# Matmuls that repeat existing ones into an unread half bank, in the two input phases of a macaron block kernel

## The chip, the cores and the metric

The kernel runs on all 8 cores of one Trainium2 chip. Every core works alone on two of the 16 sequences; the cores share nothing but memory bandwidth. The metric is the time of one execution in device microseconds, which is that of the slowest core. TensorE (PE) multiplies, VectorE (DVE) and ScalarE (ACT) do the elementwise work, and GpSimd (POOL) and SyncE (SP) mostly issue DMAs.

## The reference

The input is 16 sequences of 4096 tokens with 1024 channels. In short:

```python
x = x + 0.5 * ffn(layernorm(x))
x = x + attn(layernorm(x))
x = x + 0.5 * ffn(layernorm(x))

def ffn(x):                      # Win [1024, 64], W1, b1, W2 [64, 16], Wout [64, 1024]
    s = x @ Win + bin_
    h = relu(s[..., None] * W1 + b1)          # 16 inner units for each of 64 channels
    g = einsum('btmh,mh->btm', h, W2) + b2
    return g @ Wout + bout

def attn(x):                     # additive attention, 16 heads of 64
    q = x @ Wq + bq
    k = x @ Wk + bk
    q_w = softmax((q @ Wqa + bqa) / 8, axis=tokens)
    pooled_q = sum over tokens of q_w * q
    qk = k * pooled_q
    k_w = softmax((qk @ Wka + bka) / 8, axis=tokens)
    pooled_k = sum over tokens of k_w * qk
    return (pooled_k * q) @ Wt + bt + q
```

## The kernel before, in words

Each core runs three phases for each of its two sequences (`si` is 0 and 1). Phase A reads the input and does the first FFN, phase B pools the attention and folds its weights into one matrix, phase C applies that matrix, does the second FFN and writes the output. The change touches phase A alone.

Phase A works on 8 tiles of 512 tokens, as a pipeline over a counter `k` that is written out by hand: every engine has its own program, in fixed order, and semaphores join them. In round `k` TensorE does, in this order: the row of reciprocal deviations of tile `k-4` (L404); the projection of tile `k` onto the 64 FFN channels and the score columns, 32 matmuls of 66 or 82 columns (L422); the transposes that bring the scaled FFN input of tile `k-1` to channels by tokens (L362, in `ffn_in`, into the lower half of bank `pb[6]`); for the first sequence alone the 32 transposes of the next input tile (L385, in `turn`); four small matmuls for tile `k-2` (L436); the sum over the inner units of tile `k-1` (L373, in `ffn_sum`); and for tile `k-2` the eight half blocks of the FFN output (L447), which write banks `pb[0]` and `pb[1]` in turn.

In `ffn_sum` DVE makes the 16 inner units of a tile one after the other (L755), each 256 columns of 128 channels, in a ring of 12 buffers. TensorE waits for each unit and accumulates it over a diagonal of weights into the lower half of `pb[7]`. ScalarE brings the sum out (L1140, L1142) into `gte_s`, the left operand of L447 two rounds on.

The eight half blocks of L447 are added to the tokens by DVE (L848). A bank can be written again when DVE has added its half block: from the third half block on, TensorE waits for the addition two before. When a block of 128 tokens is whole, ScalarE squares and sums it (L1110). From that sum follow the deviation of the tile (DVE L788, ACT L1115, L1118, L1160), its row (ACT L1165), and then, next in ScalarE's order, the FFN input of the next tile, `sT_s` (ACT L1126), without which DVE can start no inner unit.

The upper half of `pb[6]`, columns 256 to 511, is read by nothing while phase A runs.

Of the kernel before, what the change touches and what calls it, by code (L numbers as in the profile page):

```python
# [19 lines left out]
FI = 16  # L20
# [9 lines left out]
NHS = 12  # L30
# [9 lines left out]
def build_in(nseq, stk):  # L40
# [31 lines left out]
    def sbt(name, shape, dt=F32):  # L72
        return stk.enter_context(nc.sbuf_tensor(name, list(shape), dt))
# [7 lines left out]
    gte_s = sbt("gte_s", [97, SEQ], BF16)  # L81
# [3 lines left out]
    w2d_s = sbt("w2d_s", [128, FI, 128], BF16)  # L85
    wx_s = sbt("wx_s", [97, D + NA], BF16)
# [45 lines left out]
    h_s = hbuf_s[:].bitcast(BF16).rearrange("p (h n) -> p h n", n=256)  # L132
# [6 lines left out]
    pb = [stk.enter_context(nc.psum_tensor("pb%d" % i, [128, 512], F32)) for i in range(8)]  # L139
# [29 lines left out]
    def fidx(si, phase, t):  # L169
        return si * 2 * NT + phase * NT + t  # L170
# [4 lines left out]
    def blk(b):  # L175
        return slice(b * 128, (b + 1) * 128)

    def half(v):
        return slice(v * 512, (v + 1) * 512)
# [127 lines left out]
    def tensor_program(e):  # L307
# [3 lines left out]
        for c in range(NCH):  # L311
            mm = e.matmul(pb[0][:, 0:FM], onesf_s[:], winf_s[:, c, :],
                          start=(c == 0), stop=(c == NCH - 1))
# [44 lines left out]
        def ffn_in(f):  # L358
            e.wait_ge(S["v_st"], f + 1)
            e.wait_ge(S["s_sT"], f)  # L360
            for b in range(2):
                mm = e.matmul(pb[6][:, blk(b)], st_s[:, f % 2, b].rearrange("p h n -> p (h n)"),  # L362
                              eyeb_s[:], start=True, stop=True)
            mm.then_inc(S["p_tr"], 1)

        def ffn_sum(f):
            e.wait_ge(S["s_g"], 2 * f)
            for h in range(FI):
                if (f, h) in s_unit:
                    e.wait_ge(S["s_h"], s_unit[f, h])  # L370
                else:
                    e.wait_ge(S["v_h"], v_unit[f, h])
                e.matmul(pb[7][:, 0:256], w2d_s[:, h, :], h_s[:, (FI * f + h) % NHS, :],  # L373
                         start=(h == 0), stop=(h == FI - 1)).then_inc(S["p_dg"], 1)

        def turn(t):
            e.wait_ge(S["ld_xN%d" % t], 16)
            if t == 0:
                e.wait_ge(S["v_wmz"], 2)
            for b in range(4):  # L380
                n = 2 * t + b // 2
                if n > 0:
                    e.wait_ge(S["v_xt" if b % 2 else "s_xt"], n)
                for c in range(NCH):
                    mm = e.transpose(turned[b % 2][:, blk(c)], xN_s[:, 4 * t + b, blk(c)],  # L385
                                     eyeb_s[:])
                mm.then_inc(S["p_xt"], 1)

        def phase_a(si):
            if si == 0:  # L390
                turn(0)
            if si > 0:
                e.wait_ge(S["v_x3"], 8 * NT * si)
                e.wait_ge(S["v_ext"], 8 * NT * si)
            for k in range(NT + 4):
                if 0 <= k - 4:
                    t = k - 4
                    q = si * NT + t
                    e.wait_ge(S["s_ri"], q + 1)
                    if q > 0:  # L400
                        e.wait_ge(S["s_rr"], q)
                    e.wait_ge(S["v_xw"], 2 * (si * NT + min(k - 2, NT)))
                    for b in range(4):
                        mm = e.matmul(pb[5][96:97, blk(b)], rib_s[:, 4 * t + b:4 * t + b + 1],  # L404
                                      eyeb_s[:], start=True, stop=True)
                    mm.then_inc(S["p_rr"], 1)
                if k < NT:
                    q = si * NT + k
                    if si > 0:
                        e.wait_ge(S["ld_xT%d" % k], 16 * si)  # L410
                    else:
                        e.wait_ge(S["s_xt"], 2 * (k + 1))
                        e.wait_ge(S["v_xt"], 2 * (k + 1))
                    e.wait_ge(S["v_pj"], 2 * q)
                    ncol = NX if si == 0 and k < early else NA
                    if q == 0:
                        e.wait_ge(S["v_win"], 1)
                    if k > 0:
                        e.wait_ge(S["v_st"], fidx(si, 0, k))
                    for b in range(4):  # L420
                        for c in range(NCH):
                            mm = e.matmul(pb[4][:, b * NA:b * NA + ncol], xT_s[:, k, c, blk(b)],  # L422
                                          wa_s[:, c, 0:ncol], start=(c == 0),
                                          stop=(c == NCH - 1))
                    mm.then_inc(S["p_pj"], 1)
                if 0 <= k - 1 < NT:
                    ffn_in(fidx(si, 0, k - 1))
                if si == 0 and k + 1 < NT:
                    turn(k + 1)
                if 0 <= k - 2 < NT:  # L430
                    t = k - 2
                    e.wait_ge(S["s_g"], 2 * (fidx(si, 0, t) + 1))
                    if t >= 2:
                        e.wait_ge(S["s_rr"], si * NT + t - 1)
                    for b in range(4):
                        mm = e.matmul(pb[5][:, b * NA:(b + 1) * NA], gte_s[0:65, blk(4 * t + b)],  # L436
                                      wx_s[0:65, D:D + NA], start=True, stop=True)
                    mm.then_inc(S["p_wg1"], 1)
                if 0 <= k - 1 < NT:
                    ffn_sum(fidx(si, 0, k - 1))  # L440
                if 0 <= k - 2 < NT:
                    t = k - 2
                    for u in range(8):
                        n = 8 * (si * NT + t) + u
                        if 8 * t + u >= 2:
                            e.wait_ge(S["v_x1"], n - 1)
                        e.matmul(pb[u % 2][:], gte_s[0:65, blk(4 * t + u // 2)],  # L447
                                 wx_s[0:65, half(u % 2)], start=True, stop=True).then_inc(
                            S["p_x1"], 1)
                if si == 0 and k == early - 1:  # L450
                    score_weights()
                if si == 0 and k == 6:
                    e.wait_ge(S["ld_wtT"], 16)
                    e.wait_ge(S["v_x1"], 8 * (k - 1))
                    for j in range(NCH):
                        for c in range(NCH):
                            mm = e.matmul(pb[j // 4][:, (j % 4) * NX:(j % 4 + 1) * NX],
                                          r1_s[:, c, blk(j)], wa_s[:, c, 0:NX],
                                          start=(c == 0), stop=(c == NCH - 1))
                    mm.then_inc(S["p_y0"], 1)  # L460
                    e.wait_ge(S["v_y0"], 2)
# [151 lines left out]
        def phase_c(si):  # L613
            for k in range(NT + 2):
                if k < NT:
                    products(si, k, 0)
                if 0 <= k - 2:
                    outputs(si, k - 2, 1)
                if 0 <= k - 1 < NT:
                    ffn_in(fidx(si, 1, k - 1))  # L620
                if k < NT:
                    products(si, k, 1)
                if 0 <= k - 2:
                    outputs(si, k - 2, 2)
                if k < NT:
                    products(si, k, 2)
                if 0 <= k - 2:
                    outputs(si, k - 2, 3)
                if 0 <= k - 1 < NT:
                    ffn_sum(fidx(si, 1, k - 1))  # L630
                if k < NT:
                    products(si, k, 3)
                if 0 <= k - 1 < NT:
                    outputs(si, k - 1, 0)

        for si in range(nseq):
            phase_a(si)
            phase_b(si)
            phase_c(si)
# [674 lines left out]
```

## Time and profile before

| | us |
|---|---|
| median of 3 runs | 988.13 (986.61 to 989.24) |
| profiled execution, its own time | 987.93 |
| its span on the slowest core (core 0) | 986.4 |
| spans of the other cores | 976.1 to 984.5 |

The profile is one execution. A tile or stage is found in it by the line numbers above. Busy shares are shares of the span of core 0: PE 74%, DVE 55%, ACT 38%. The granted clock of TensorE is a share of 2.4 GHz: 1.00 is 2.4 GHz and 0.50 is 1.2 GHz, and a value between them is a stretch that had both. Its mean over the span is 0.807 on core 0 and 0.806 to 0.814 on the cores.

### The profile page before, as it was taken

What the parts mean: (1) busy time and instruction counts of PE and PEld (TensorE: products, weight loads), DVE (VectorE), ACT (ScalarE), POOL (GpSimd) and SP (SyncE); (2) the same over time, 40 slices, a digit from 0 to 9 for tenths busy, and PEclk for the clock granted to TensorE, in tenths of its full rate; (3) what the DMA queues carried; (4) which work ended last, traced back from release to release, by engine and by line L of the source; (5) the groups of instructions that cost most, each with busy time, mean ns of one, the idle gap of its engine ahead of it and who ended that gap; (6) DMA issues with size and microseconds to landing.
All of it is one profiled execution on the core that took longest, in us unless ns stands there. A gap on an engine that the chain in (4) does not pass through costs nothing.

```text
span 986.4 us, 16616 instructions; the slowest of 8 cores (976.1 to 986.4 us)
## 1 busy us (share of the span) xinstructions
PE 728.0 (74%) x5262; PEld 364.4 (37%) x5262; DVE 541.6 (55%) x1471; ACT 370.3 (38%) x739; POOL 29.9 (3%) x41
## 2 busy tenths in 40 slices
PE   1367787545469989999975777645449999999995
PEld 1344354114234444444432333213324444444441
DVE  3556766642332356666674778753241246666666
ACT  1747875520001233333335878450001123333332
POOL 1100000000000000000000100000000000000000
PEclk9978677555669999999985765655559999999995
DMA  8999402806200506999999890002500001222224
GB/s 219 136 202 170 75 1 27 134 13 121 51 1 1 86 23 116 179 180 177 177 189 218 129 155 1 1 0 35 137 1 1 1 1 65 98 96 86 86 86 171
DMA packets 37449, 89.91 MB, mean 91 GB/s; under 512 B 3506, under 2 KB 11954, under 8 KB 36724
## 3 DMA queue, kind: packets, MB, share of 16 engines
q0 software_dynamic: 25632, 44.34, 31.3%
q1 hardware_dynamic: 11732, 44.50, 12.5%
q8 instruction: 46, 0.75, 0.3%
q14 instruction: 39, 0.32, 0.1%
HBM read 97.51 MB, written 35.65 MB: 135 GB/s over the span
## 4 chain that ended last, share of the span: by engine, by line
PE 61%; DVE 18%; issue 9%; ACT 7%; DMA 4%; DVEq 1%; ACTq 0%; POOL 0%; POOLq 0%; SPq 0%
PE pb L594 23%; PE pb L373 8%; PE pb L559 6%; DVE xN_s L848 6%; ACT junk_s L1110 3%; PE pb L610 3%; PE pb L601 3%; PE pb L447 3%; DMA wxt_s<-woutT_l 3%; PE pb L479 2%; DVE hbuf_s L755 2%; DVE r_s L1059 2%; PE pb L597 2%; PE pb L537 1%; PE pb L504 1%
## 5 line engine op out<-in xcount | busy, mean ns | idle before, releaser
L594 PE MATMUL pb<-m_s,xT_s 128*128 128x512 bf16 x1024 | 256.2, 378 | 1.2 <-DVE mg_s L995 1.2
L1110 ACT ACTIVATE junk_s<-xN_s 128x1024 bf16<-128x1024 bf16 x192 | 202.7, 1055 | 130.7 <-DVE xN_s L1005 93.3
L1005 DVE SCALAR_TENSOR_TENSOR xN_s<-pb,stat_r,xN_s 128x512 bf16<-128x512 f32 x128 | 96.0, 750 | 140.9 <-PE pb L601 140.9
L594 PEld LDWEIGHTS pb<-m_s,xT_s 128*128 128x128 bf16 x1024 | 95.5, 97 | 120.1 <-issue 11.5
L373 PE MATMUL pb<-hbuf_s,w2d_s 128*128 128x256 bf16 x512 | 111.9, 308 | 33.1 <-DVE hbuf_s L755 33.0
L755 DVE TENSOR_SCALAR hbuf_s<-sT_s,inner_s,nb_s 128x256 bf16<-128x256 bf16 x448 | 119.1, 343 | 7.7 <-ACT sT_s L1126 7.7
L597 PE MATMUL pb<-m_s,xT_s 128*128 128x66 bf16 x512 | 99.0, 193 | 0.0
L848 DVE TENSOR_TENSOR xN_s<-pb,xN_s 128x512 bf16<-128x512 f32 x128 | 83.2, 687 | 12.9 <-PE pb L447 10.0
L1059 DVE TENSOR_TENSOR r_s<-pb,xN_s 128x512 f32<-128x512 f32 x128 | 81.6, 682 | 9.9 <-PE pb L610 6.8
L373 PEld LDWEIGHTS pb<-hbuf_s,w2d_s 128*128 128x128 bf16 x512 | 49.9, 99 | 97.1 <-issue 90.9
L447 PE MATMUL pb<-wx_s,gte_s 65*128 65x512 bf16 x128 | 63.9, 522 | 27.6 <-DVE xN_s L848 26.9
L1134 ACT ACTIVATE hbuf_s<-sT_s,inner_s 128x256 bf16<-128x256 bf16 x64 | 33.2, 589 | 126.5 <-PE pb L373 126.5
L559 PE MATMUL pb<-r_s 128*128 128x512 bf16 (+1 forms) x384 | 63.9, 330 | 14.4 <-DVE r_s L984 14.4
L597 PEld LDWEIGHTS pb<-m_s,xT_s 128*128 128x128 bf16 x512 | 49.3, 96 | 7.7
L1196 ACT ACTIVATE m_s<-pb 128x512 bf16<-128x512 f32 (+1 forms) x24 | 11.4, 473 | 105.5 <-PE pb L559 105.5
L601 PE MATMUL pb<-mg_s,gte_s 97*128 97x512 bf16 x128 | 48.4, 378 | 0.0
L559 PEld LDWEIGHTS pb<-r_s 128*128 128x128 bf16 x384 | 29.7, 99 | 48.5 <-issue 20.5
L610 PE MATMUL pb<-wx_s,go_s 64*128 64x512 bf16 x128 | 42.8, 424 | 4.3 <-ACT go_s L1142 2.6
L385 PE MATMUL pb<-eyeb_s,xN_s 128*128 128x128 bf16 x256 | 23.6, 263 | 30.1 <-DVE eyeb_s L662 16.3
L422 PE MATMUL pb<-wa_s,xT_s 128*128 128x82 bf16 (+1 forms) x512 | 35.7, 261 | 12.2 <-DVE st_s L835 4.3
L990 DVE CAST m_s<-pb 128x512 bf16<-128x512 f32 (+1 forms) x24 | 12.9, 537 | 52.4 <-PE pb L559 52.4
L1190 ACT ACTIVATE xs_s<-xs_s 128x512 f32<-128x512 f32 x4 | 2.5, 635 | 99.2 <-DVE xs_s L891 99.2
(186 smaller groups left out, 697.3 us busy)
## 6 DMA issues: line engine op xcount, KB each, us to landing
out<-r_s SPq DMA_DIRECT2D x64, 512.0 KB, 3.3
xN_s<-xN POOLq DMA_DIRECT2D x16, 1024.0 KB, 22.6
xT_s<-xT POOLq DMA_DIRECT2D x8, 1024.0 KB, 17.0
r_s<-wqT_l SPq DMA_DIRECT2D x1, 4096.0 KB, 18.5
r_s<-wkT_l POOLq DMA_DIRECT2D x2, 2048.0 KB, 29.1
r_s<-wq_l POOLq DMA_DIRECT2D x2, 2048.0 KB, 17.8
m_s<-wk_l POOLq DMA_DIRECT2D x2, 2048.0 KB, 17.3
r_s<-wt_l POOLq DMA_DIRECT2D x2, 2048.0 KB, 23.5
```

The source lines that it names most:

```text
L373: e.matmul(pb[7][:, 0:256], w2d_s[:, h, :], h_s[:, (FI * f + h) % NHS, :], start=(h == 0), stop=(h == FI - 1)).then_inc(S["p_dg"], 1)
L447: e.matmul(pb[u % 2][:], gte_s[0:65, blk(4 * t + u // 2)], wx_s[0:65, half(u % 2)], start=True, stop=True).then_inc(S["p_x1"], 1)
L559: mm = e.matmul(pb[u % 4][:, 0:cs.stop - cs.start], r2_s[:, j, blk(c)], r1_s[:, j, cs], start=(j == 0), stop=(j == NCH - 1))
L594: e.matmul(out[:], xT_s[:, k, c, blk(b)], m_s[:, c, half(v)], start=(c == 0), stop=False)
L597: e.matmul(ext, xT_s[:, k, c, blk(b)], m_s[:, c, D:ME], start=(c == 0), stop=False)
L601: e.matmul(out[:], gte_s[:, blk(4 * k + b)], mg_s[:, half(v)], start=False, stop=True).then_inc(S["p_mm"], 1)
L610: e.matmul(pb[2 * (i % 2) + v][:], go_s[:, blk(b)], wx_s[0:64, half(v)], start=True, stop=True).then_inc(S["p_o"], 1)
L755: e.tensor_scalar(out=h_s[:, n % NHS, :], in0=sT_s[:, f % 2, :], scalar1=inner_s[:, 0, h:h + 1], scalar2=nb1_s[:, h:h + 1], op0=ALU.mult, ...
L848: e.tensor_tensor(out=xN_s[:, b, half(u % 2)], in0=pb[u % 2][:], in1=xN_s[:, b, half(u % 2)], op=ALU.add).then_inc(S["v_x1"], 1)
L1005: e.scalar_tensor_tensor(out=xN_s[:, nb, half(v)], in0=pb[pair + v][:], scalar=stats["r1"][:, nb:nb + 1], in1=xN_s[:, nb, half(v)], op0=AL ...
L1059: e.tensor_tensor(out=ob_s[:, slot, half(v)], in0=pb[pair + v][:], in1=xN_s[:, nb, half(v)], op=ALU.add).then_inc(S["v_x3"], 1)
L1110: e.activation(out=junk_s[:], in_=xN_s[:, nb, :], func=AF.Square, bias=0.0, scale=1.0, accum_out=stats[key][:, nb:nb + 1]).then_inc(S["s_s ...
```

## The change

Two kinds of matmul are added to phase A, both into `pb[6][:, 256:512]`. In `ffn_sum`, when it is called from phase A, every one of the 16 matmuls is preceded by a copy of itself (same weights, same inner unit), behind the wait for that unit. Before each of the half blocks 2 to 7 of a tile, ahead of the wait for its bank, two matmuls of 256 columns use the block's own operands. `wx_s` here has columns 0 to 511 in both. No wait and no semaphore is added, and nothing reads what is written.

```diff
-        def ffn_sum(f):
+        def filled(h, f):
+            e.matmul(pb[6][:, 256:512], w2d_s[:, h, :], h_s[:, (FI * f + h) % NHS, :],
+                     start=True, stop=True)
+
+        def ffn_sum(f, fill=False):
             e.wait_ge(S["s_g"], 2 * f)
             for h in range(FI):
                 if (f, h) in s_unit:
                     e.wait_ge(S["s_h"], s_unit[f, h])
                 else:
                     e.wait_ge(S["v_h"], v_unit[f, h])
+                if fill:
+                    filled(h, f)
                 e.matmul(pb[7][:, 0:256], w2d_s[:, h, :], h_s[:, (FI * f + h) % NHS, :],
                          start=(h == 0), stop=(h == FI - 1)).then_inc(S["p_dg"], 1)
...
                 if 0 <= k - 1 < NT:
-                    ffn_sum(fidx(si, 0, k - 1))
+                    ffn_sum(fidx(si, 0, k - 1), fill=True)
                 if 0 <= k - 2 < NT:
                     t = k - 2
                     for u in range(8):
                         n = 8 * (si * NT + t) + u
+                        if u >= 2:
+                            for v in range(2):
+                                e.matmul(pb[6][:, 256:512], gte_s[0:65, blk(4 * t + u // 2)],
+                                         wx_s[0:65, 256 * v:256 * v + 256], start=True, stop=True)
                         if 8 * t + u >= 2:
                             e.wait_ge(S["v_x1"], n - 1)
```

## Rows read from the trace of the kernel before

**Rows 1.** The page: busy shares, and the granted clock in 40 slices.
```profile
PE 728.0 (74%) x5262; PEld 364.4 (37%) x5262; DVE 541.6 (55%) x1471; ACT 370.3 (38%) x739; POOL 29.9 (3%) x41
PEclk9978677555669999999985765655559999999995
```

**Rows 2.** Windows: length, busy per engine, clock, DMA; phase A, phase A, phase C.
```profile
57.77:204.27 146.50, 107.51 (x802) 57.03 (x802) 97.21 (x277) 91.71 (x180) 4.01 (x5) 0.70 0.57 95
526.00:655.41 129.41, 89.33 (x524) 40.93 (x524) 92.94 (x272) 89.04 (x185) 3.85 (x5) 0.62 0.48 82
782.00:986.40 204.40, 179.27 (x1072) 81.91 (x1072) 125.58 (x320) 67.16 (x136) 0.00 (x0) 0.95 0.21 83
```

**Rows 3.** Chain of waits, start and length: a sum, then two half blocks.
```profile
605.93 4.22 PE pb L373 x16
...
610.82 0.70 DVE xN_s L848
611.53 0.14 issue
611.66 0.60 PE pb L447
```

**Rows 4.** Timeline of DVE in the same tile: the units, and the last operation before L848.
```profile
605.44 4.19 DVE L755 TENSOR_SCALAR hbuf_s<-sT_s,inner_s,nb_s 128x256 bf16<-128x256 bf16 x16 [0.54 <-ACT sT_s L1126]
610.02 0.42 DVE L835 TENSOR_TENSOR st_s<-pb,stat_r 128x256 bf16<-128x256 f32 x1
```

**Rows 5.** Timeline of PE: the gap between half blocks and sum, two tiles.
```profile
619.82 0.31 PE L436 MATMUL pb<-wx_s,gte_s 65*128 65x82 bf16 x4 [1.06 <-ACT gte_s L1165]
620.84 4.22 PE L373 MATMUL pb<-hbuf_s,w2d_s 128*128 128x256 bf16 x16 [0.71 <-DVE hbuf_s L755]
634.26 0.43 PE L436 MATMUL pb<-wx_s,gte_s 65*128 65x82 bf16 x4 [3.06 <-ACT gte_s L1165]
```

**Rows 6.** Windows of the sum stages (L373): length, PE busy, clock.
```profile
57.77:62.02 4.25, 4.22 (x17) 0.50 1.09 226
81.19:85.14 3.95, 3.95 (x17) 1.00 1.02 141
184.23:188.11 3.88, 3.88 (x17) 0.50 0.54 80
539.93:544.14 4.21, 4.13 (x17) 0.59 1.02 152
576.74:580.75 4.01, 4.01 (x16) 0.59 1.18 199
591.19:595.16 3.97, 3.97 (x16) 0.58 0.00 0
605.93:609.95 4.02, 4.02 (x17) 0.50 0.00 0
635.28:639.25 3.97, 3.97 (x16) 0.54 0.02 4
```

**Rows 7.** Chain of waits: matmuls back to back, 82 columns, 82, 512.
```profile
107.86 2.22 PE pb L422 x32
...
333.56 1.73 PE pb L594 x8
...
544.14 1.41 PE pb L422 x32
```

**Rows 8.** Windows of the half-block stages (L447), and their sum over 16.
```profile
136.50:141.72 5.22, 3.20 (x9) 0.89 0.00 0
648.88:654.82 5.94, 4.50 (x13) 0.50 0.00 0
sum 90.26, PE 62.66; mean PE 3.92
```

**Rows 9.** Timeline of PE: one half block while the clock is high.
```profile
627.12 0.38 PE L447 MATMUL pb<-wx_s,gte_s 65*128 65x512 bf16 x1 [0.22 <-DVE xN_s L848]
```

## The prediction, made before the change was run

> **What bounds the kernel now.** I read the page first, for the clock, then the windows by phase, then the chain of waits and the timeline inside one tile, and last the clock stage by stage.
>
> The page shows PE busy for 74% of the span and a granted clock that stands at 9 or more in phase C and falls to 5 to 8 in the phases before [rows 1]. By phase the clock is 0.70 in the first phase A and 0.62 in the second, against 0.95 in phase C [rows 2]; part of phase A is at 1.2 GHz, part at 2.4 GHz, and the change can act only there, in 146.5 + 129.4 = 275.9 us.
>
> In phase A no engine is full: in the second one PE is busy 89.3, DVE 92.9 and ACT 89.0 of 129.4 us [rows 2]. The chain goes from engine to engine once a tile. DVE makes 16 inner units in 4.19 us, one every 0.262 us [rows 4], and PE's sum beside them takes 4.22 us [rows 3]: it starts one unit late and keeps DVE's pace. DVE has three small operations after the units, until 610.44 [rows 4], and its first addition starts at 610.82 [rows 3], so PE is at most 0.4 us late there. The half blocks run as a loop of DVE 0.70, issue 0.14, PE 0.60 [rows 3] and 0.09 more back to DVE, 1.53 us a pair at 1.2 GHz. At 2.4 GHz the same matmul takes 0.38 us [rows 9], the loop is 1.31 us, and DVE alone needs nearly that for its two additions. After them PE waits for ScalarE's chain: 1.06 us, or 3.06 in the last rounds, before L436, and 0.71 us more before the first unit [rows 5].
>
> **The change part by part.** It adds 16 matmuls a sum, 16 sums: 256. And 6 x 2 in each of 16 half-block stages: 192. Together 448, each with its weight load, and no wait. What counts is whether PE keeps DVE's pace with twice the columns, and at which clock it has to.
>
> *Price of columns.* At 1.2 GHz 32 matmuls of 82 columns take 2.22 us, 0.846 ns a column; at 2.4 GHz 8 of 512 take 1.73 us, 0.422 ns [rows 7]. A unit with its copy is 512 columns: 0.433 us low, 0.22 us high. DVE delivers one every 0.262. So the copy is hidden at the high level, and at the low one it lets PE fall behind by 0.17 us a unit. A sum wholly at the low level takes 16 x 0.433 = 6.9 us against 4.2: up to 2.7 us more, 2.5 after the small slack. At the high level the last unit comes some 0.1 us later, which fits into DVE's three operations.
>
> *A sum that begins low and rises.* Six of the 16 begin at 1.2 GHz [rows 6]. The mean clock of a stage says when it rose: 0.59 over 4.21 us is 0.76 us at the high level, so 3.45 us low; 0.58 over 3.97 gives 3.3; 0.54 gives 3.65; at 57.77 and 184.23 it was low for the whole stage, about 4 us; at 605.93 likewise, with no rise after it either (the following half blocks are at 0.50). With the copies, t us low do t/0.433 units and the rest go at 0.22: for 3.45, 8.0 units, then 8.0 x 0.22 = 1.76, sum 5.2, against 4.2: +1.0, or +0.8 where DVE's operations follow. For 4.2: 9.7 units, then 1.39, sum 5.6: +1.35, or +1.2. So 57.77 costs 1.3 (PE's own next matmuls follow), 184.23 1.2, 539.93 0.95 (the projection follows), 591.19 0.8, 605.93 between 0.8 and 2.5, I take 1.7, and 635.28 0.9. Together 6.9 us. Once PE is late here everything is: the addition is followed by ScalarE's squares and the next tile's input, with no slack in the chain.
>
> *A sum that begins high.* Three are at 1.00 throughout, as 81.19 [rows 6]: nothing is added. Seven begin high and fall inside, as 576.74 at 0.59. What PE did before it explains part of these: the waits of [rows 5] lie just ahead, and the copies do not fill them; but a sum itself is denser now and may hold the clock. The cost is between 0 (held) and about 1 us (3.4 low, then high) each. I take half of them falling: 3.5 x 0.85 = 3.0 us.
>
> *Half blocks.* Their 16 stages take 90.26 us; one that is mostly high takes 5.22 [rows 8]. If all were high the gain is 90.26 - 16 x 5.22 = 6.7 us. Of this 2 x 0.72 belongs to the last stage of each sequence, which no sum precedes, 5.94 at 0.50 [rows 8] and after a wait of over 3 us. The other 14 leave 5.3. The copies keep PE dense up to and through them, and at the high level 1024 columns take 0.43 us of the 0.65 that DVE needs for a half block, so they hide. I take 4.8 us gained. At the low level a half block becomes 1024 x 0.846 = 0.87 us of PE, a pair 1.73 instead of 1.53: 0.6 us more a stage. For the last stages I take 0.2 each, 0.4 together, between a gain of 1.4 for both and a loss of 1.2.
>
> *The rest.* The projection and the transposes after the half blocks get quicker at the high level, 2.22 to 1.41 us [rows 7], but ScalarE's squares, deviation and row run beside them, and PE then only waits longer for `gte_s`: 0, at most 0.2 us a tile gained in the first sequence, 1.5 in all. The weight loads of the copies lie beside matmuls. The supply of 896 more PE instructions shows in no row of before; between 0 and 2 us, the value taken is 0, since PE waits in every tile for other engines. Phases B and C begin after waits that stay.
>
> Sum: 6.9 + 3.0 + 0.4 - 4.8 = +5.5 us. The profiled execution took 987.93, so 993.4. The median of the runs is 988.13, 0.2 above it; this makes no difference, and the forecast is 993.5.
>
> **The rivals.**
>
> *All high (faster).* The copies keep PE busy enough that the waits of 1 to 2 us no longer drop the clock: 2.4 GHz at the start of nearly every sum, and only the first sums of each sequence, which come out of long waits, pay 1.3 and 0.95. Then 2.3 - 5.3 - 1.5 = -4.5, or 983.5; with the last stages and the late sums high too, 981.5. For it: three sums at 1.00 after waits of a microsecond. Against: seven fell all the same soon after such a wait, 576.74 to 0.59 with the wait just ahead [rows 6], and waits of 3.06 us are in the last rounds [rows 5]. The Trainium skill, "TensorE: Matmul & The Clock Gate", section "Loop structure matters more than you think", says that matmuls kept back to back stay at the full clock and that copying out of PSUM on DVE does not disturb this; by that rule the half blocks and sums would be high. The trace agrees in phase C, 0.95. It is decided by how many of the sums start at 0.50: under four of 16, and the change gains.
>
> *Even.* Sums lose about what half blocks gain: the seven that fell are held, and 605.93 rises early. 6.9 - 0.9 + 0.4 - 5.3 - 0.5 = +0.6: 988.5.
>
> *The copies lift no clock.* The matmuls on 65 rows count for little and half-block stages stay as they are: 6.9 + 3.0 + 0 = +9.9, 997.8, and with the pairs at 1.73 where low some 1000 to 1003. Against: stages of half blocks are at 0.50 now while PE works 4.5 of 5.9 us, and a projection that runs densely after one is followed by 1.00.
>
> *Low throughout.* Every sum at 0.433 a unit: 16 x 2.5 = 40, half blocks 16 x 6.5 - 90.3 = 13.7: 1042. It is the far end; nothing speaks for it, as the clock rises in four of six low sums or right behind them with half the columns.
>
> **How the numbers follow.** Forecast (sums that start low lose more than half blocks gain) 0.57, its own range 990 to 999. All high 0.14, even 0.14, no lift 0.12, low throughout 0.03. A measurement of this kernel tells about 0.3% (3 us) from no change, so same is 985.2 to 991.1. Faster is the all-high case, 0.14. Same is the even case and the low edge of the forecast, 0.20. Slower is the rest, 0.66. The range of 8 in 10 reaches from the all-high side to the no-lift side: 984 to 1003.
>
> **What would show each step.** In the sum stages: copies as twice 32 PE instructions a stage; stages that begin at 0.50 with a length of 5.0 to 5.6 us, those at 1.00 with 4.2. In the half-block stages: 5.2 to 5.3 us at 0.9 or more, and no longer 5.9. DVE L848 waiting for L447 before its first addition only where the sum was low. In phase A the mean clock up from 0.62 and 0.70 to about 0.8. The forecast is wrong if fewer than four sums start at 0.50, or if half blocks stay at 5.9, or if phases B and C change by more than a microsecond.

## The result: 998.21 us against 988.68, and the profile after

The changed kernel takes 998.21 us (median of 4 runs), the kernel before beside it 988.68; the ratio is 1.0109, with a 95% interval of 1.0084 to 1.0134. The change makes the kernel about 10 us slower. In some comparisons below a few executions, of either kernel, ran in a slower state, with a lower clock on one die or both; they are left out of every ratio, but not of the medians.

The cores differ by about as much as the change (before 976.1 to 986.4 us, after 986.4 to 994.7), and the slowest is core 0 before and core 1 after. So I worked out from the traces the mean of all eight cores for each phase, from PE's first instruction in it to its first in the next. For phase A there are three more columns: over the 14 tiles in which half blocks follow a sum, the time from DVE's first inner unit to its first addition ("sums"), and that from there to the end of the last addition before the next unit ("additions"; at the end of each sequence these are two stages with the wait between them); and the number of the 16 sums at whose start the clock was low (read 0.55 us after DVE's first unit, about where PE begins).

| us, mean of 8 cores | phase A, 1st / 2nd | phase B, 1st / 2nd | phase C, 1st / 2nd | whole core | sums | additions | low at start |
|---|---|---|---|---|---|---|---|
| before | 166.6 / 130.6 | 116.0 / 118.5 | 204.4 / 204.3 | 981.3 | 73.7 | 99.3 | 7.9 |
| changed | 169.6 / 135.3 | 118.4 / 118.7 | 203.3 / 204.5 | 990.9 | 82.4 | 96.3 | 7.6 |

The 9.6 us are 3.0 and 4.6 in the two phases A, and 2.4 in the first phase B, which the change does not touch, less 1.1 in the first phase C and with the rest small. In phase A the sums lose 8.6 us and the additions win 3.0.

The page after, busy shares and clock in 40 slices, against [rows 1]:

```profile
PE 747.5 (75%) x5710; PEld 402.2 (40%) x5710; DVE 541.5 (54%) x1471; ACT 370.9 (37%) x739; POOL 30.2 (3%) x41
...
PEclk9978986755569999999995988765558999999995
```

448 matmuls more, 19.5 us more of PE busy, and DVE and ACT as before. Windows of the two phases A and of phase C between them (core 1; length, busy time per engine, clock, DMA share), against [rows 2]:

```profile
57.94:212.20 154.26, 118.36 (x1031) 76.37 (x1032) 99.38 (x282) 95.11 (x188) 3.96 (x5) 0.77 0.54 90
332.84:535.00 202.16, 179.38 (x1072) 81.90 (x1073) 125.69 (x320) 71.75 (x144) 12.40 (x15) 0.96 0.72 150
535.00:669.60 134.60, 98.36 (x753) 60.12 (x754) 92.39 (x273) 92.42 (x192) 3.10 (x4) 0.77 0.42 74
```

The clock did rise, 0.70 to 0.77 and 0.62 to 0.77, and yet phase A is longer. The windows of the sums say why (core 1 after; length, PE busy, clock), against [rows 6]:

```profile
57.94:64.16 6.22, 6.22 (x33) 0.56 1.09 220
...
82.32:86.38 4.06, 4.06 (x32) 1.00 1.10 143
...
184.46:190.47 6.01, 6.01 (x32) 0.57 0.82 120
...
545.10:550.02 4.92, 4.92 (x33) 0.70 0.70 154
...
596.46:601.30 4.84, 4.84 (x32) 0.71 0.01 3
...
642.17:648.03 5.86, 5.86 (x33) 0.58 0.00 0
...
sum 77.83, PE 77.82; mean PE 4.86
```

A sum at 1.00 takes 4.06 us, against 3.95 before; one that is partly at 1.2 GHz takes 4.8 to 6.2, where the kernel before needed 3.9 to 4.25 at any clock: its 16 sums took 64.60 us on core 0, these 77.83 on core 1.

The half blocks (core 1 after), against [rows 8]:

```profile
119.50:124.63 5.13, 4.17 (x22) 1.00 0.00 0
...
586.46:591.50 5.04, 4.12 (x23) 1.00 0.89 189
...
657.24:663.77 6.53, 6.26 (x23) 0.50 0.00 0
...
sum 84.90, PE 71.00; mean PE 4.44
```

The stages behind a sum are at 5.0 to 5.6 us; the last of each sequence, which no sum precedes, is at 1.2 GHz throughout and went from 5.94 to 6.53. One low sum, first in the timeline of DVE, then in the chain of waits, against [rows 3, 4]:

```profile
595.97 4.19 DVE L765 TENSOR_SCALAR hbuf_s<-sT_s,inner_s,nb_s 128x256 bf16<-128x256 bf16 x16 [1.16 <-ACT sT_s L1136]
600.55 0.41 DVE L845 TENSOR_TENSOR st_s<-pb,stat_r 128x256 bf16<-128x256 f32 x1
602.28 2.01 DVE L858 TENSOR_TENSOR xN_s<-pb,xN_s 128x512 bf16<-128x512 f32 x3 [1.32 <-PE pb L457]
```

```profile
598.97 0.21 PE pb L379
599.18 0.21 PE pb L367
599.50 0.11 PE pb L367
599.72 0.11 PE pb L367
```

DVE makes its 16 units in the same 4.19 us, then waits 1.32 us for PE (0.4 us before). At the low level each matmul of a unit takes 0.21 us, 0.43 for a unit and its copy, at the high level 0.11 and 0.22.

### The profile page after: what moved, and what is told of

Its sections match the earlier page's. It is cut to its first block, busy times and chain, and to the rows that moved or that the text cites. A ratio compares the mean times of both kernels' runs of the same rounds, so it can differ in the third digit from the quotient of the medians.

```text
span 994.7 us, 17512 instructions; the slowest of 8 cores (986.4 to 994.7 us)
## 1 busy us (share of the span) xinstructions
PE 747.5 (75%) x5710; PEld 402.2 (40%) x5710; DVE 541.5 (54%) x1471; ACT 370.9 (37%) x739; POOL 30.2 (3%) x41
## 4 chain that ended last, share of the span: by engine, by line
PE 65%; DVE 16%; issue 9%; ACT 5%; DMA 3%; DVEq 1%; ACTq 0%; POOL 0%; POOLq 0%; SPq 0%
PE pb L604 23%; PE pb L379 7%; PE pb L569 6%; DVE xN_s L858 5%; PE pb L367 4%; PE pb L620 3%; PE pb L611 3%; DMA wxt_s<-woutT_l 2%; PE pb L489 2%; PE pb L457 2%; ACT junk_s L1120 2%; DVE r_s L1069 2%; PE pb L607 2%; PE pb L547 1%; PE pb L514 1%
## 5 line engine op out<-in xcount | busy, mean ns | idle before, releaser
L379 PE MATMUL pb<-hbuf_s,w2d_s 128*128 128x256 bf16 x512 | 123.0, 303 | 15.3 <-DVE hbuf_s L765 15.3
L367 PE MATMUL pb<-hbuf_s,w2d_s 128*128 128x256 bf16 x256 | 77.9, 322 | 17.3 <-DVE hbuf_s L765 17.3
L1144 ACT ACTIVATE hbuf_s<-sT_s,inner_s 128x256 bf16<-128x256 bf16 x64 | 33.2, 589 | 126.5 <-PE pb L379 126.5
L379 PEld LDWEIGHTS pb<-hbuf_s,w2d_s 128*128 128x128 bf16 x512 | 53.4, 106 | 46.0 <-issue 35.7
L457 PE MATMUL pb<-wx_s,gte_s 65*128 65x512 bf16 x128 | 50.6, 416 | 13.7 <-DVE xN_s L858 10.0
L1206 ACT ACTIVATE m_s<-pb 128x512 bf16<-128x512 f32 (+1 forms) x24 | 11.4, 473 | 105.8 <-PE pb L569 105.8
L367 PEld LDWEIGHTS pb<-hbuf_s,w2d_s 128*128 128x128 bf16 x256 | 29.0, 113 | 39.0 <-issue 20.0
```

Source lines behind the costliest of these rows:

```text
L367: e.matmul(pb[6][:, 256:512], w2d_s[:, h, :], h_s[:, (FI * f + h) % NHS, :], start=True, stop=True)
```

## The experiments

Twelve kernels ran; the kernel before was at 988.7 to 990.5 us beside them. Their means over the cores, as above, with the mean of the four pooling stages of phase B (64 matmuls each) and of the two score stages (288 matmuls of 16 columns each):

| | median us | ratio to before (95%) | A 1st / 2nd | B 1st / 2nd | sums | additions | one pooling | scores 1st / 2nd |
|---|---|---|---|---|---|---|---|---|
| before | | | 166.6 / 130.6 | 116.0 / 118.5 | 73.7 | 99.3 | 5.5 | 10.9 / 12.8 |
| changed | 998.2 | 1.0109 (1.0084 to 1.0134) | 169.6 / 135.3 | 118.4 / 118.7 | 82.4 | 96.3 | 5.9 | 11.6 / 12.3 |
| sum_only | 998.7 | 1.0096 (1.0078 to 1.0114) | 168.8 / 136.8 | 117.8 / 118.6 | 83.4 | 96.0 | 5.9 | 11.0 / 12.2 |
| half_only | 995.9 | 1.0061 (1.0041 to 1.0082) | 168.5 / 134.2 | 117.7 / 119.8 | 73.6 | 105.9 | 5.9 | 10.9 / 13.5 |
| narrow32 | 995.2 | 1.0066 (1.0046 to 1.0086) | 168.3 / 132.7 | 119.5 / 120.7 | 73.4 | 104.4 | 5.9 | 12.8 / 14.0 |
| gap_all | 993.5 | 1.0038 (1.0021 to 1.0054) | 167.7 / 130.2 | 119.9 / 118.2 | 75.2 | 98.2 | 5.7 | 13.4 / 12.8 |
| half128 | 988.7 | 1.0008 (0.9993 to 1.0023) | 164.5 / 130.7 | 118.3 / 120.3 | 73.6 | 98.0 | 5.9 | 11.4 / 13.8 |
| after128 | 999.3 | 1.0113 (1.0096 to 1.0131) | 170.6 / 133.4 | 118.0 / 119.8 | 84.9 | 94.8 | 5.9 | 11.1 / 13.5 |
| gap128 | 984.2 | 0.9959 (0.9940 to 0.9978) | 160.9 / 126.5 | 120.3 / 119.9 | 73.5 | 92.7 | 5.8 | 14.0 / 13.7 |
| pool_fill | 988.6 | 0.9994 (0.9980 to 1.0007) | 167.1 / 132.1 | 117.3 / 115.0 | 73.7 | 100.0 | 3.9 | 14.1 / 13.8 |
| place37 | 992.1 | 1.0020 (1.0002 to 1.0037) | 166.2 / 130.6 | 120.2 / 120.0 | 73.8 | 99.5 | 5.8 | 13.4 / 13.8 |
| gap_place | 981.4 | 0.9903 (0.9875 to 0.9931) | 161.0 / 128.0 | 116.8 / 116.8 | 74.6 | 93.1 | 5.7 | 11.2 / 11.2 |
| shift | 993.8 | 1.0036 (1.0020 to 1.0053) | 167.4 / 132.2 | 117.8 / 119.9 | 73.3 | 100.1 | 5.9 | 10.9 / 13.2 |
| gap_pool2 | 973.7 | 0.9836 (0.9807 to 0.9864) | 162.5 / 127.5 | 113.3 / 112.3 | 73.7 | 92.5 | 3.8 | 11.2 / 10.9 |

Each of these means comes from one profiled execution. How far they can be trusted is shown by place37, shift and pool_fill, which leave the sums and half blocks as in the kernel before: their sums are 73.3 to 73.8 us and their additions 99.5 to 100.1, against 73.7 and 99.3. In shift and pool_fill the phases A, which end at PE's first matmul of phase B, hold 1 us of what was added there.

### Which copies cost, and what of them

The two kinds of copy were taken apart.

```diff
 # sum_only
-                        if u >= 2:
-                            for v in range(2):
-                                e.matmul(pb[6][:, 256:512], gte_s[...], wx_s[...], ...)
 # half_only
-                    ffn_sum(fidx(si, 0, k - 1), fill=True)
+                    ffn_sum(fidx(si, 0, k - 1))
 # narrow32
-            e.matmul(pb[6][:, 256:512], w2d_s[:, h, :], h_s[:, (FI * f + h) % NHS, :],
+            e.matmul(pb[6][:, 256:288], w2d_s[:, h, :], h_s[:, (FI * f + h) % NHS, 0:32],
```

> The copies ahead of the half blocks are left out, those in the sums stay. Theory of the low clock: the sums lose what they lose in the changed kernel (14 stages together about +8.6 us, the two first sums 2 to 3 more), and the half blocks gain less than there, since nothing holds the clock through them: the additions of 14 stages stay near 99 us instead of 96. So some 999 to 1003 us. Rival, number of instructions: 192 of 448 matmuls are gone, so the loss shrinks to about 57% of 9.5, 994 us.

> The copies in the sums are left out, those ahead of the half blocks stay. Theory of the low clock: no sum gets longer than 5.4 us from its first unit to the first addition; the copies ahead of half blocks lift the clock in some stages (gain up to 3 us) and make a pair slower in stages that begin low (up to 0.6 us a stage), so the time is 985 to 990 us, not slower than the kernel before by more than 2 us. Rival, number of instructions: 43% of the loss, 992 us or more.

> Every copy stays, but those in the sums have 32 columns instead of 256 (the copy covers part of the unit). Theory of the low clock: a unit with its copy is 288 columns, 0.24 us at 1.2 GHz, under the 0.262 us in which DVE makes one, so no sum gets longer: as half_only, 985 to 990 us. Rival, cost by instruction or weight load: the sums stay as long as with 256 columns, 998 us.

The sums behaved as the theory of the low clock says: 83.4 us with their copies alone, 73.6 without them, and 73.4 with copies of 32 columns, which are as many instructions and as many weight loads. So it is the columns that cost, 256 more a unit at 1.2 GHz, and not the instructions.

The additions did not. sum_only, expected at 999 to 1003 us, took 998.7; it was to leave the additions near 99 us and has 96.0, the same as the changed kernel: the gain in the half blocks comes from the copies in the sums, which leave the clock high, and the 192 copies of the half blocks bring nothing in sum (over the cores a stage behind a sum is 5.19 us with them and 5.26 without, the last of each sequence 6.61 and 6.00). Alone they even cost 6.6 us (105.9), and half_only, expected at 985 to 990 us, took 995.9. Windows of four of its half-block stages (core 0; length, PE busy, clock):

```profile
100.88:106.35 5.47, 4.56 (x22) 0.85 1.07 183
171.10:177.60 6.50, 6.27 (x22) 0.50 1.05 142
...
567.23:573.72 6.49, 6.26 (x21) 0.50 1.02 143
642.58:649.08 6.50, 6.27 (x21) 0.50 0.00 0
```

In three of the four PE is busy for about 6.27 of 6.50 us, and the clock does not rise. narrow32 shows the same (104.4), which is why it too missed its 985 to 990 us.

### The waits between half blocks and sum

gap_all puts matmuls that nothing reads, on 128 rows and 256 columns, into the waits of [rows 5] as well; 12 more a tile stand in the transposes of the first sequence, from the fourth tile on.

```diff
+        def gap(n):
+            for i in range(n):
+                e.matmul(pb[7][:, 256:512], w2d_s[:, i % FI, :], w2d_s[:, 0:2, :],
+                         start=True, stop=True)
...
+                    if k >= 8:
+                        gap(28)
+                    elif si == 1 or k == 7:
+                        gap(16)
                     if t >= 2:
                         e.wait_ge(S["s_rr"], si * NT + t - 1)
...
                 if 0 <= k - 1 < NT:
+                    e.wait_ge(S["s_g"], 2 * fidx(si, 0, k - 1))
+                    gap((16 if si else 8) if k == 1 else 8 if si == 0 and k < 7 else 5)
                     ffn_sum(fidx(si, 0, k - 1), fill=True)
```

> The changed kernel, and more matmuls that nothing reads, 256 columns each, in the waits between half blocks and sum: 12 ahead of the third transposed block in the first sequence, 16 (28 in the last two rounds) ahead of the wait for the row of the tile before, and 5 to 8 (16 at the first sum of the second sequence) before the first unit, all into the upper half of pb[7]. Theory of the low clock: the wait between half blocks and sum is what drops the clock, so with it filled most sums are at 1.00 and take 5.2 us from first unit to first addition, the additions 5.25 a stage; all high, 982 to 986 us, faster than before. Rival, copies cost by themselves whatever the clock: slower than the changed kernel, over 1000 us. If the fillers themselves overrun the waits at the low clock, the stretch from last addition to first unit gets longer than 3.63 and 6.3 us.

The sums fell from 82.4 to 75.2 us, with 2.75 of 16 low at their start instead of 7.6. (At PE's own first matmul of a sum, which comes later here behind the fillers, the clock was low in 1 of 16.) That settles the sums: it is the wait ahead of them that makes them begin low. But the kernel took 993.5 us, not 982 to 986, since the clock now fell somewhere else (core 0; the first half blocks behind a sum, the last ones, and what follows):

```profile
599.80:602.60 2.80, 1.80 (x12) 1.00 0.01 3
602.60:605.62 3.02, 2.76 (x12) 0.77 0.00 0
605.62:609.48 3.86, 3.86 (x44) 0.50 0.02 4
```

The clock drops inside the half blocks, in a stretch in which PE is busy for 2.76 of 3.02 us, and behind one in which it was busy for 1.80 of 2.80; the projection and the fillers behind them run at 1.2 GHz, where they overrun the wait that they were to fill. What sets the half blocks and their copies apart from the sums, which hold the clock, is that they have 65 rows of 128.

### Rows

```diff
-                                e.matmul(pb[6][:, 256:512], gte_s[0:65, blk(4 * t + u // 2)],
-                                         wx_s[0:65, 256 * v:256 * v + 256], start=True, stop=True)
+                                e.matmul(pb[6][:, 256:512], w2d_s[:, 2 * u + v - 4, :],
+                                         w2d_s[:, 0:2, :], start=True, stop=True)
```

This was put into half_only (half128), into the changed kernel (after128) and into gap_all (gap128). The copies now read other operands too, the diagonal weights of the sum in place of the block's own; the half blocks themselves keep their 65 rows.

> As half_only (copies ahead of the half blocks, none in the sums), but these copies have 128 rows instead of 65 (weights and columns of the FFN diagonal), same count and same columns. Theory of the rows: in half_only and in the changed kernel the clock stays or falls to 1.2 GHz inside half blocks although PE is dense there, as their matmuls fill 65 of 128 rows; with 128 rows the clock rises inside them, and the additions of 14 stages take 97 to 101 us instead of 105.9 (half_only), the whole 988 to 992 us. Rival, rows don't matter (columns or busy time do): additions 105 to 106 us and 996 us, as half_only.

> The changed kernel with 128 rows in the copies ahead of the half blocks. Theory of the rows: the clock no longer falls inside the half blocks (5.25 us a stage where it now takes 5.46 to 5.72), additions 95 us in 14 stages, and the projection after them starts at 2.4 GHz; but the waits between half blocks and sum stay, and with a longer idle PE there, at least 6 of 16 sums still start or turn low: sums 80 to 83 us, the whole 994 to 998 us. Rival, rows don't matter: as the changed kernel, additions 96.3 us, 998 us.

> gap_all (copies in sums and half blocks, and filled waits) with 128 rows in the copies ahead of half blocks. In gap_all the clock fell inside the half blocks, so the projection and the fillers behind it ran at 1.2 GHz and overran the waits. Theory: with 128 rows all of phase A from the second tile on is at 2.4 GHz, sums 73 us, additions 95 us, phase A together 292 to 294 us against 297.3 before and 297.8 in gap_all; the whole 983 to 986 us, if phase B costs as before. Rival, the copies cost by themselves: no better than gap_all's 993.5.

half128 has the columns, the instructions and the places of half_only, and 98.0 us of additions where that has 105.9; by the ratios it is some 5 us faster, and it is equal to the kernel before. The clock in the half blocks behind a sum, over 14 stages of all 8 cores, is 0.90 against 0.71, and 9 of the 112 stages are wholly at 1.2 GHz against 32; with the waits filled it is 1.00 in gap128 and 0.92 in gap_all. So the sort of copy decides. That it is its rows, and not what else is different in its operands, is the likely reading and was not tested alone. Two stages (core 0 of half128, against those of half_only above):

```profile
101.15:106.41 5.26, 4.36 (x22) 0.95 1.01 171
...
169.76:174.86 5.10, 4.24 (x21) 1.00 1.02 147
```

gap128 has nearly all of phase A at the high level: over the whole of its two phases A the clock is 0.95 and 0.94 on the mean of the cores, against 0.72 and 0.60 before. Windows over most of both phases A, of gap128 and then of the kernel before (core 0):

```profile
78.75:159.86 81.11, 68.70 (x722) 1.00 0.36 56
...
545.00:650.00 105.00, 90.24 (x771) 0.99 0.35 55
```

```profile
81.19:160.00 78.81, 60.61 (x418) 0.77 0.38 60
...
545.00:650.00 105.00, 75.41 (x414) 0.64 0.40 63
```

Its phases A are 5.8 and 4.1 us shorter than before, sums 73.5 and additions 92.7. The forecast for phase A was 292 to 294 us and it is 287.4. after128 missed: its additions are 94.8 as expected, but its sums 84.9 instead of 80 to 83, and the kernel 999.3 instead of 994 to 998. At PE's first matmul of a sum the clock is low in 8.8 of 16, against 7.5 in the changed kernel. That the projection is done sooner with the clock held, so that PE waits longer ahead of the sum, would explain it; this is argued from gap128, which fills the same wait, and not tested alone.

### Phase B: a clock that rises by chance, and a place in the stream

gap128 gained 9.9 us in phase A and, by its ratio, only 4.1 us in all. Phase B went from 116.0 and 118.5 us to 120.3 and 119.9, with the same instructions. That the whole came out at 984.2, within the 983 to 986 us expected, is luck: phase A won more than forecast, and phase B, which was to stay, lost. In the changed kernel too the first phase B is 2.4 us longer. Two kinds of stage in it differ.

The first is the pooling, 64 matmuls after a wait of 4.3 us. It takes 4.9 us where the clock rises early inside it and 6.3 where it rises late. pool_fill adds matmuls that nothing reads in phase B, ahead of the pooling (5, 5 and 20) and of the spread (14); shift adds no PE instruction, only time on VectorE.

```diff
 # pool_fill, in pooled()
+            still(20)
             e.wait_ge(S["v_er"], n + 1)
 # shift, at the start of phase B on VectorE
+                e.memset(px_s[:, 0:512], 0.0)
+                e.memset(px_s[:, 512:1024], 0.0)
+                e.memset(pxc_s[:, 0:512], 0.0)
+                e.memset(pxc_s[:, 512:1024], 0.0)
```

> The kernel before, with four memsets on VectorE, about 2 us together, at the start of phase B; no PE instruction is added. Theory of the alignment: the clock now rises earlier or later against the 64 pooling matmuls, so the first pooling of the first sequence (5.2 us on average before, 6.0 after the change) comes out different on most cores, with the granted clock telling why; score stage and phases A stay. The kernel is 4 us slower for the memsets, 1 to 2 us more or less for the alignment: 991 to 995 us. Rival (the change's copies, not the alignment, made the first pooling longer): it stays at 5.2 us here.

> The kernel before, phase A untouched; in phase B matmuls that nothing reads are added in the waits ahead of the 64 pooling matmuls (5, 5 and 20 of 256 columns) and ahead of the spread (14). Theory of the alignment: phase B of the first sequence took 115.6 us on 7 of 8 cores before and 117.5 to 120.8 on 7 of 8 after the change because the clock rises inside the 64 pooling matmuls or only behind them, by where phase A ends; with the waits filled it is up before them on every core, they take 3.6 to 4.5 us instead of 4.8 to 6.3, and phase B is 3 to 6 us shorter in each sequence: 978 to 984 us. Rival, phase B's length hangs on loads (weights of phase C) and not on the clock: it stays at 115.6 to 120 us in sum, 988 us.

The first pooling in the timeline of PE, before, in shift and in gap_pool2 (core 0 of each):

```profile
216.43 4.93 PE L479 MATMUL pb<-xN_s,junk_s 128*32 128x512 bf16 x64
```

```profile
213.88 6.28 PE L479 MATMUL pb<-xN_s,junk_s 128*32 128x512 bf16 x64
```

```profile
210.38 3.63 PE L517 MATMUL pb<-xN_s,junk_s 128*32 128x512 bf16 x63
```

With four memsets, 2.1 us, the first pooling went from 5.2 us to 6.1 on the mean of the cores, and in the changed kernel to 6.0. The copies are not needed for it: a shift of the work is enough. (shift also makes a wait of PE ahead of the pooling 1 us longer, so how much of it is the shift and how much the longer wait stays open.) In place37, without either, it is 5.6. pool_fill took the poolings to 3.9 us each, 6.6 us in all. And yet it was not faster (988.6 us, expected 978 to 984). Its score stages had grown, from 10.9 and 12.8 us to 14.1 and 13.8, which takes back 4.2 of them.

In that stage PE executes 288 matmuls of 16 columns with their weight loads and no wait. It runs, stands still, and runs on. The row behind the stop of the kernel before (core 0):

```profile
248.23 0.20 PE L539 MATMUL pb<-wgk_s,gte_s 65*128 65x16 bf16 x1 [3.04 <-issue]
```

"issue" is time in which PE waited for nothing that the profile shows. Counted in matmuls from the start of the stage, the stops of the first sequence stand after 179 on every core before, after 211 (on two cores also after 83) in the changed kernel, after 142 and 270 in gap128, after 121 and 249 in pool_fill. They are 128 apart, and they move by the number of matmuls added ahead of them: 224 in the changed kernel, 58 in pool_fill. place37 adds only 37 matmuls of one column, in a wait; gap_place writes 91 and 48 of gap128's fillers as two of half the columns.

```diff
 # place37
+                    if si == 0 and k == 9:
+                        for i in range(37):
+                            e.matmul(pb[7][:, 511:512], w2d_s[:, i % FI, :], oneb_s[:, 0:1],
+                                     start=True, stop=True)
                     if t >= 2:
                         e.wait_ge(S["s_rr"], si * NT + t - 1)
```

> The kernel before, with 37 matmuls of one column that nothing reads, in the last round of the first phase A, in a wait of PE of over 3 us; PE's clock and the length of phase A stay as they are, only the place of everything behind them in PE's stream of instructions moves by 37. In the score stage of phase B (288 matmuls of 16 columns) PE stands still 2 to 5 us at places that are always 128 matmuls apart: after 179 of them in the first sequence before; after 83 and 211 in the changed kernel, which has 224 matmuls more there (179 - 224 is -45, and 83 - 128 too); after 142 and 270 in gap128. Theory of the place: here the stops come after 142 and 270 (first sequence) and 118 and 246 (second), as in gap128 and pool_fill; the score stage takes 14 and 13.8 us instead of 10.9 and 12.8, the kernel is 3 to 5 us slower than before, 992 us. Rival (clock or loads decide, not the place): 10.9 and 12.8 us and 989 us.

> gap128 with 91 fillers of the first sequence and 48 of the second written as two of 128 columns instead of one of 256: same columns, other places. Theory of the place: the stops in the score stage move back to after 179 of 288 in the first sequence and near 60 and 188 in the second; the stage takes 11 and 11.5 to 12.5 us instead of 14.0 and 13.7, phase A stays at 161 and 126.5 us, all 979 to 982 us. Rival: the score stage stays at 14 us, 984 us.

The stops of place37 in the first sequence (core 0), then the one of gap_place:

```profile
245.15 0.20 PE L541 MATMUL pb<-wkt_s,xT_s 128*128 128x16 bf16 x1 [3.32 <-issue]
...
249.70 0.38 PE L541 MATMUL pb<-wkt_s,xT_s 128*128 128x16 bf16 x8 [0.97 <-issue]
```

```profile
240.84 0.17 PE L569 MATMUL pb<-wgk_s,gte_s 65*128 65x16 bf16 x1 [3.03 <-issue]
```

On all eight cores place37 stops after 142 and 270 in the first sequence and after 118 and 246 in the second, and gap_place after 179 alone and 188 alone. These places were written down beforehand; one more, near 60 in the second sequence of gap_place, had no stop. The score stages are 13.4 and 13.8 us in the one, 11.2 and 11.2 in the other. The theory of the place holds: 37 matmuls that cost nothing by themselves made the score stages 2.5 and 1.1 us longer, and phase B 4.3 and 1.5 with what changed in the poolings. The kernel was 2 us slower by its ratio, not 3 to 5.

What PE waits for at a stop is in the traces, in their DMA queue 8, which the profile calls "instruction". The stop of the kernel before, 245.19 to 248.23 us, holds one transfer of that queue; the windows 238 to 245 and 248.3 to 251 us of the same stage hold none:

```profile
q8 instruction: 1, 0.02, 2.2%
```

It began at 245.75, landed at 246.81, and PE ran on 1.42 us later. So it is at each of the 343 stops in the score stages of all cores of all 14 traces: PE runs on 0.7 to 1.6 us (median 1.4) after a transfer of this queue landed. Each of these transfers is of 16 KB. The kernel before has 46 and gap_pool2 55, 9 more for 1152 matmuls more, which is one for 128 matmuls with their weight loads. At the places 128 matmuls from a stop where PE did not stop, the last transfer had as a rule landed long before (median 5.3 us). The reading is that PE's instructions arrive in blocks of this size, and that a dense stretch of small matmuls uses one up before the next has come.

### All three together

gap_pool2 is gap128 with the fillers of pool_fill and with places chosen by the count above (24 and 83 fillers as pairs).

> gap128, the fillers of pool_fill in phase B, and places chosen (24 fillers in the first sequence and 83 in the second as pairs of 128 columns) so that the stops of the score stage fall near 60 and 188. If the three effects add up: phase A 161 and 126.5 us, the four poolings 3.9 us each instead of 5.2 to 5.7, score stage 11 to 12 us: 971 to 976 us. If the time won in the poolings is taken back by the supply of PE's instructions, the score stage grows to 14 us and more: 977 to 981 us.

It takes 973.65 us, 0.9836 of the kernel before (0.9807 to 0.9864), faster than both kernels. Its page:

```profile
PE 788.3 (81%) x6414; PEld 434.9 (45%) x6414; DVE 540.5 (56%) x1471; ACT 370.5 (38%) x739; POOL 29.6 (3%) x41
```

The phases A are 4.1 and 3.1 us shorter than before, the phases B 2.7 and 6.2. The gain in the poolings was not taken back: the score stages are at 11.2 and 10.9 us, with one stop each, after 188; the other place that was expected, near 60, had none.

Some of the gain is lost in a place that the table leaves out. The first phase C is 207.2 us there, 206.5 in gap128 and 207.7 in gap_place, against 204.4 before. All of it lies at its end, where the chain goes through one output DMA (core 0 before, then core 6 of gap_place):

```profile
516.96 10.97 DMA out<-r_s
```

```profile
510.98 15.59 DMA out<-r_s
```

In gap_place it began 6.0 us sooner and landed only 1.4 sooner. What makes it take longer is not tested.

## Why the prediction was right in direction and short in size

- **Columns at the low level decide the sums: right.** The price of a unit and its copy (0.43 us low, 0.22 high), the whole loss passing into the chain, and high sums costing nothing were all found, and narrow32 shows that it is the columns. The two terms for the 14 sums with additions behind them are 1.2 + 0.8 + 1.7 + 0.9 + 3.0 = 7.6 us; they lost 8.6. The first sum of all was put at 1.3 and that of the second sequence at 0.95; on the mean of the cores PE took 6.0 and 5.7 us for them instead of 4.2, so they grew by 1.8 and 1.4.
- **How many begin low: right against its bound, and in its two terms partly by luck.** On the mean of the cores 7.6 of 16, well over the four below which the change would have gained. gap_all then showed that the waits make them so. The working took six that begin low, from core 0, which was not typical (7.8 before on the mean of the cores), and three and a half more that fall inside; after the change 7.5 began low and 2.1 fell inside (5.1 before). One term was too small and the other too large.
- **Half blocks: right in sign, too large, and for the wrong reason.** The gain was put at 4.8, less 0.4 for the last stages, so 4.4 us; it was 3.0. The last stages cost 0.6 each, their upper bound, not 0.2. The sentence that failed is that the copies keep PE dense up to and through them and so hold the clock. The copies of the half blocks hold nothing that can be seen in the time: without them the additions are the same (96.0), and alone they cost 6.6 us. Of "the copies lift no clock", the rival at 0.12, the mechanism was right for the half blocks and wrong for the sums, whose 128-row copies lifted it for both.
- **Phase A together:** +5.5 us forecast, +7.6 measured.
- **"Phases B and C begin after waits that stay": the step that failed.** It was priced at 0 and cost 2.4 us in the first phase B, of which 0.8 is the first pooling, 0.7 the score stage, 0.3 the second pooling and 0.5 the two stages behind the poolings (16 matmuls of 512 columns each) that met a lower clock. No instruction there had changed. The prediction had said that more than a microsecond in B or C would make it wrong, and in this step it was. "The supply of 896 more PE instructions" was bounded at 0 to 2 us and taken at 0, as PE waits in every tile for other engines. The bound holds for this kernel (0.7 us more in the first score stage, 0.5 less in the second), but the reason does not: the supply is waited for in phase B, where PE waits for no engine. That the two nearly cancel is luck of the places; in pool_fill the same stages cost 4.2 us.
- **The rival "all high":** its price, 981.5 to 983.5, is about what gap128 (984.2) and gap_place (981.4) reached once the waits were filled and the copies had all rows. The Trainium skill, "TensorE: Matmul & The Clock Gate", section "Loop structure matters more than you think", ties the full clock to matmuls that stay back to back. The traces agree for the sums that begin high (1.00 at 4.06 of 4.06 us busy) and for gap128 (1.00 at 68.70 of 81.11 us busy), and not for the half blocks of half_only, at 0.50 with PE busy for 6.27 of 6.50 us on 65 rows.

## What to carry to other kernels

Filling a wait of TensorE with more of the work that the wait belongs to makes every low stretch longer; fill the idle time ahead of the work, here with matmuls on all 128 rows, and check in the granted clock stage by stage that the level rose before the critical matmuls begin. A gain or loss of a few us elsewhere, in code that was not touched, is not to be called noise before it is looked at: here it was where the phase met the clock and where a dense stretch of small matmuls stood in the stream of instructions, and both could be moved.

## What the runs showed of the hardware that was not expected

- Matmuls on 65 rows, dense, left the clock at 1.2 GHz for a whole stage (0.50 over 6.50 us), and from the high level it fell during them; the same number with the same columns on 128 rows, from other operands, raised it (0.90 against 0.71 over the half blocks, 98.0 against 105.9 us of additions).
- In a stretch of 288 matmuls of 16 columns without waits PE stood still for 0.4 to 5.2 us at places 128 matmuls apart, 37 matmuls inserted some 50 us earlier moved these places by exactly 37, and PE ran on 0.7 to 1.6 us after a 16 KB transfer of the DMA queue "instruction" had landed.
- The same 64 pooling matmuls took 3.6, 4.9 or 6.3 us, by the clock that they met, and within one kernel it differed from core to core (4.9 to 6.5 us for the first pooling before).
